# Chunk 0 of an interaction network built on the chip instead of through DRAM, with a stacked last tile and a reordered start

### What is the reference?

```python
e = stack([tbl_f[ids[:, f]] for f in range(39)], axis=1)      # 2048 x 39 x 16, f32
xk = e
for W, b in ((w0, b0), (w1, b1), (w2, b2)):                   # 39x39x128, 39x64x128, 39x64x128
    z = relu(einsum('bhd,bkd,hks->bsd', e, xk, W) + b)
    # layers 0 and 1: the first 64 of z are the next xk, the other 64 go to the output; layer 2: all
logit = concat(outputs, axis=1).sum(-1)                       # 2048 x 256
h = relu(concat([logit, dense_ctx]) @ W_top1 + b_top1)        # 272 -> 512
y = relu(h @ W_top2 + b_top2) @ W_top3                        # 512 -> 256 -> 1
```

### What does the change do?

Chunk 0 no longer goes through DRAM. VectorE places its five lookups (`place`), TensorE gathers them into columns by matmuls with selection matrices, ScalarE and VectorE split the columns into a high and a low half stacked on the partitions (`x0_two`), and matmuls with picking matrices (`spread`) repeat them into PSUM as the layer 0 pairs, and as `xh` tiles that ScalarE copies to SBUF (`fill`). The weights are loaded by SyncE in eight pieces, with waits between them, ahead of the loads of chunk 1; those of layer 2 are split after layer 1 of chunk 0. GpSimd looks up 15 columns ahead instead of 20 and then one beside each of the first 16 subtractions. The last tile of layers 1 and 2 holds field 39 in both halves of the partitions: `high` is zero in the lower half there, so `low` holds the whole product below and the remainder above, and two short matmuls (with `w_high` and `w_low`) take the place of three. The split tiles are the last of a part instead of the first. In `sequence`, for chunks 1 and 2, the first half of layer 2 of the chunk before stands ahead of layer 0 of the next chunk. ScalarE reads out layer 1 of chunk 0 before the first high half of layer 1 of chunk 1. The warm-up is 24 matmuls of 128 columns instead of 16 of 512, and 20 more stand before layer 1 of chunk 0. The top weights share the memory of `xh`, and are loaded late.

```diff
-SPLIT_TILES = [(layer, part * GT + at) for layer in (1, 2) for part in range(PARTS) for at in range(SPLIT[part])]
-WHOLE_TILES = [(layer, part * GT + at) for layer in (1, 2) for part in range(PARTS) for at in range(SPLIT[part], GT)]
+SPLIT_TILES = [(layer, (part + 1) * GT - SPLIT[part] + at) for layer in (1, 2) for part in range(PARTS) for at in range(SPLIT[part])]
+WHOLE_TILES = [(layer, part * GT + at) for layer in (1, 2) for part in range(PARTS) for at in range(GT - SPLIT[part])]
...
+FILLS = PARTS * GT // 2
...
-GATHER_FIRST = 4
-WARM = 16
+GATHER_FIRST = 15
+UNDER_WAY = [LOOKUPS, 2, 2]
+GATHER_EACH = 16
+WARM = 24
+BRIDGE = 20
...
 def sequence():
@@ -85,10 +102,11 @@
     order = [Group(0, 0, part) for part in range(len(PARTS0))]
     for c in range(CHUNKS):
         order += [Group(1, c, part) for part in range(PARTS)]
-        if c + 1 < CHUNKS:
-            order += [Group(0, c + 1, part) for part in range(len(PARTS0))]
-        if c:
-            order += [Group(2, c - 1, part) for part in range(PARTS)]
+        after = [Group(0, c + 1, part) for part in range(len(PARTS0))] if c + 1 < CHUNKS else []
+        if c in (1, 2):
+            order += [Group(2, c - 1, part) for part in range(2)] + after + [Group(2, c - 1, part) for part in range(2, PARTS)]
+        else:
+            order += after + [Group(2, c - 1, part) for part in range(PARTS if c else 0)]
     return order + [Group(2, CHUNKS - 1, part) for part in range(PARTS)]
...
+        placed = xh[:, PARTS]
+        picks = low[0:PAIRED].rearrange("p s t w -> p (s t w)")
+        pick_xh, pick_pair = picks[:, 0:TK * P], picks[:, TK * P:TK * P + (T0 + 1) * ROWS0]
...
+        fill_ps = [b[:, 0:2 * W] for b in (x0_ps, z1, xk1, z2[0], z2[1], xk2[0], xk2[1])]
+        FILL_BANK = [0, 1, 2, 3, 4, 5, 6, 0, 3, 4]
+        FIRST_FILLS = 3
+        first_pairs = late[0:ROWS0, 0:T0 * W].rearrange("p (t w) -> p t w", w=W)
...
+        def halves(part):
+            many = GT - is_stacked(part)
+            pieces = [(0, 0, 2 * part * GT, GT), (HALF, 0, (2 * part + 1) * GT, many)]
+            return pieces + [(HALF, many, 2 * part * GT + many, 1)] * (many < GT)
...
+            sp.dma_start(w0_sb[0:ROWS0], w0_fwd).then_inc(s_w0, 16)
+            sp.dma_start(w0_swapped[0:ROWS0], w0_swp).then_inc(s_w0, 16)
+            def load_stage(i, part):
+                first, last = i * SPLITS, (i + 1) * SPLITS - 1
+                if part == 0:
+                    sp.dma_start(stage[i][:, 0:GT], w12[:, first:first + GT, :]).then_inc(s_stage[i][0], 16)
+                    return
+                sp.dma_start(stage[i][:, GT:SPLITS - 1], w12[:, first + GT:last, :]).then_inc(s_stage[i][1], 16)
+                for lo in (0, HALF):
+                    sp.dma_start(stage[i][lo:lo + HALF, SPLITS - 1:SPLITS], w12[0:HALF, last:last + 1, :]
+                                 ).then_inc(s_stage[i][1], 16)
+            def load_whole(i, part):
+                at = slice(i * WHOLES + part * GT, i * WHOLES + (part + 1) * GT)
+                sp.dma_start(w_whole[:, at, :], w12[:, 2 * SPLITS + at.start:2 * SPLITS + at.stop, :]
+                             ).then_inc(s_whole[i][part], 16)
+            sp.wait_ge(s_first[0], 16)
+            load_stage(0, 0)
+            sp.wait_ge(s_w0, 32)
+            load_stage(0, 1)
+            sp.wait_ge(s_stage[0][0], 16)
+            load_whole(0, 0)
+            sp.wait_ge(s_stage[0][1], 3 * 16)
+            load_whole(0, 1)
+            sp.wait_ge(s_whole[0][0], 16)
+            load_stage(1, 0)
+            sp.wait_ge(s_whole[0][1], 16)
+            load_stage(1, 1)
+            sp.wait_ge(s_stage[1][0], 16)
+            load_whole(1, 0)
+            sp.wait_ge(s_stage[1][1], 3 * 16)
+            load_whole(1, 1)
...
-            store_x0(0)
-            for c in range(AHEAD):
+            store_x0(1)
+            for c in range(1, AHEAD):
                 load_pair0(c)
-                store_x0(c + 1)
+                sp.wait_ge(s_x0col, 1)
                 if c == AHEAD - 1:
                     sp.wait_ge(s_wlow, PIECES)
                 for part in range(PARTS):
+                    if part == PARTS // 2:
+                        store_x0(c + 1)
                     load_xh(c, part)
...
-                for n in range(some.start, min(some.stop, GATHER_FIRST * LOOKUPS)):
+                for n in range(some.start, min(some.stop, GATHER_FIRST)):
+                    if n >= LOOKUPS:
+                        pool.wait_ge(s_first[n - UNDER_WAY[n // LOOKUPS]], 16)
                     look_up(n)
-            at = GATHER_FIRST * LOOKUPS
+            at = GATHER_FIRST
             for s in range(len(SUBS)):
                 pool.wait_ge(s_high, s + 1)
+                if s == 0:
+                    pool.wait_ge(s_fillps, FILLS)
+                    pool.wait_ge(s_hzero, 1)
                 if s >= LOWS:
                     pool.wait_ge(s_lowsum, s - LOWS + 1)
                 pool.tensor_tensor(low_sub(s), prod_sub(s), high_sub(s).bitcast(F32), ALU.subtract).then_inc(s_low, 1)
-                if at < N_LOOKUPS and s % (2 * PARTS) < LOOKUPS:
+                if at < N_LOOKUPS and (s < GATHER_EACH or s % (2 * PARTS) < LOOKUPS):
...
+            def fill(i):
+                act.wait_ge(s_fillps, i + 1)
+                act.activation(xh[:, 0:PARTS].rearrange("p s t w -> p (s t w)")[:, 2 * i * W:2 * (i + 1) * W],
+                               fill_ps[FILL_BANK[i]], ACT.Copy).then_inc(s_fill, 1)
+            def split_weights(i):
+                act.wait_ge(s_stage[i][0], 16)
+                act.wait_ge(s_stage[i][1], 3 * 16)
                 act.activation(w_high[:, piece(i), :], stage[i], ACT.Copy).then_inc(s_whigh, 1)
+            act.activation(high[0:HALF, :, MAX_SPLIT, :], sel_sb[0:HALF, 0:1].unsqueeze(2).broadcast_to([HALF, HIGHS, W]),
+                           ACT.Copy).then_inc(s_hzero, 1)
+            act.wait_ge(s_x0col, 1)
+            act.activation(x0_two[:], z1[0:PAIRED, 0:W], ACT.Copy).then_inc(s_x0high, 1)
+            act.wait_ge(s_spread, 1)
+            act.activation(x0_three[0:ROWS0, 0, :], x0_ps[0:ROWS0, 0:W], ACT.Copy).then_inc(s_three0, 1)
+            for i in range(FIRST_FILLS):
+                fill(i)
+            split_weights(0)
...
             for n, g in enumerate(GROUPS):
                 if g.layer:
                     s = SUB_OF[n]
+                    if n == first_of(1, 1):
+                        activate1(0)
                     act.wait_ge(s_prod, n + 1)
                     if s >= HIGHS:
                         act.wait_ge(s_main, SUBS[s - HIGHS] + 1)
                         act.wait_ge(s_low, s - HIGHS + 1)
-                    act.activation(high_sub(s), prod_sub(s), ACT.Copy).then_inc(s_high, 1)
+                    both = SPLIT[g.part] - is_stacked(g.part)
+                    if is_stacked(g.part):
+                        act.activation(high_sub(s)[HALF:P, both, :], prod_sub(s)[HALF:P, both, :], ACT.Copy)
+                    act.activation(high_sub(s)[:, 0:both, :], prod_sub(s)[:, 0:both, :], ACT.Copy).then_inc(s_high, 1)
                 for c in range(CHUNKS):
-                    if c and n == first_of(0, c) - 3:
+                    if c and n == first_of(0, c) - (3 if c > 1 else 1):
                         copy_x0(c)
                     if n == min(last_of(0, c) + LAG, first_of(1, c) - 1):
                         activate0(c)
-                    if n == min(last_of(1, c) + LAG + 2, first_of(2, c) - 1):
+                        if c == 0:
+                            for i in range(FIRST_FILLS, FILLS):
+                                fill(i)
+                    if c == 0 and n == last_of(1, 0):
+                        split_weights(1)
+                    if c and n == min(last_of(1, c) + LAG + 2, first_of(2, c) - 1):
...
+            def place(n):
+                rows = P if n < LOOKUPS - 1 else RW * lookups(0)[-1][1]
+                dve.wait_ge(s_first[n], 16)
+                dve.tensor_tensor(placed[0:rows, n, :].rearrange("p (b d) -> p b d", d=D),
+                                  emb[0:rows, n, :].unsqueeze(1).broadcast_to([rows, RW, D]),
+                                  own_row[0:rows].unsqueeze(2).broadcast_to([rows, RW, D]), ALU.mult
+                                  ).then_inc(s_placed, 1)
...
+            for n in range(LOOKUPS):
+                place(n)
+            dve.wait_ge(s_x0high, 1)
+            dve.tensor_tensor(x0_two[HALF:PAIRED], z1[HALF:PAIRED, 0:W], x0_two[HALF:PAIRED].bitcast(F32),
+                              ALU.subtract).then_inc(s_x0low, 1)
...
-                if g.layer == 1 and g.chunk == 0 and first:
-                    pe.wait_ge(s_wzero, 2)
-                    pe.wait_ge(s_wlow, PIECES)
+                if g.chunk == 0 and first:
+                    for part in range(2):
+                        pe.wait_ge(s_whole[g.layer - 1][part], 16)
+                    pe.wait_ge(s_wlow, g.layer)
                 for at in range(many):
```

(115 more changed lines are left out.)

118 lines of the change are left out of this document (77 added, 41 removed).

### Where does the old version spend its time?

One profiled execution on the slowest core, in us unless ns is written; L12 is line 12 of the kernel. 1 busy time (PEld: TensorE's weight loads), 2 busy tenths in 40 slices (PEclk: granted clock), 3 DMA queues, 4 the chain that ended last, 5 costly groups with the idle time before them and its releaser, 6 DMA issues.

```text
span 368.9 us, 5454 instructions; the slowest of 8 cores (364.8 to 368.9 us)
## 1 busy us (share of the span) xinstructions
PE 323.0 (88%) x1884; PEld 293.7 (80%) x1884; DVE 231.5 (63%) x198; ACT 154.8 (42%) x266; POOL 276.5 (75%) x214
## 2 busy tenths in 40 slices
PE   0006478599999999999999999999999999999997
PEld 0005357499999999999999999999999999999985
DVE  1002263676777868686868686868686886868510
ACT  0021051427272727272727272727272636354313
POOL 2776046756989898989898989898989693939630
PEclk9999579699999999999999999999999999999999
DMA  3169999999999998989799989998989899800000
GB/s 100 13 172 238 231 210 229 234 230 227 229 216 232 209 215 165 226 166 225 144 225 197 220 154 226 189 234 166 223 171 227 169 223 205 189 1 2 1 2 0
DMA packets 36962, 63.99 MB, mean 173 GB/s; under 512 B 22299, under 2 KB 25980, under 8 KB 36806
## 3 DMA queue, kind: packets, MB, share of 16 engines
q1 hardware_dynamic: 33506, 59.49, 73.4%
q10 hardware_dynamic: 868, 3.48, 3.5%
q0 software_dynamic: 2560, 0.66, 3.0%
HBM read 62.58 MB, written 1.03 MB: 172 GB/s over the span
## 4 chain that ended last, share of the span: by engine, by line
PE 81%; DMA 11%; POOL 3%; issue 3%; SPq 1%; ACT 0%; DVE 0%; DVEq 0%
PE z L523 18%; PE z L513 11%; PE z L530 10%; PE z_odd L523 9%; PE z_even L523 9%; PE z_even L530 5%; PE z_odd L530 5%; PE z L542 5%; DMA xh<-x_rows 4%; DMA x_rows<-emb 3%; PE z_even L542 3%; PE z_odd L542 2%; POOL emb L329 2%; DMA emb<-in_table_dram,rows_sb 2%; DMA ids_sb<-in_ids_dram 2%
## 5 line engine op out<-in xcount | busy, mean ns | idle before, releaser
L346 POOL TENSOR_TENSOR low<-prod,high 128x768 fp32r<-128x768 f32 (+1 forms) x128 | 197.0, 1559 | 55.7 <-ACT high L415 54.8
L415 ACT ACTIVATE high<-prod 128x768 fp32r<-128x768 f32 (+1 forms) x128 | 91.2, 734 | 90.8 <-DVE prod L474 90.3
L474 DVE TENSOR_TENSOR prod<-xh,xk 128x1280 f32<-128x1280 f32 x64 | 92.0, 1482 | 35.4 <-ACT xk L368 30.2
L523 PE MATMUL z<-prod,w_whole 128*128 128x256 f32 x320 | 82.6, 390 | 8.4 <-ACT direct L368 5.8
L329 POOL DMA_INDIRECT emb<-in_table_dram,rows_sb x80 | 77.8, 972 | 15.4 <-issue 12.3
L523 PEld LDWEIGHTS z<-prod,w_whole 128*128 128x128 f32 x320 | 57.8, 196 | 14.6 <-ACT direct L368 6.0
L513 PE MATMUL z<-prod,w_sb 117*128 117x256 f32 (+1 forms) x224 | 55.8, 391 | 8.2 <-DVE prod L474 8.2
L474 DVE TENSOR_TENSOR prod<-xh,xk_odd 128x1280 f32<-128x1280 f32 x32 | 46.3, 1484 | 14.7 <-POOL low L346 7.4
L530 PE MATMUL z<-high,w_high 128*128 128x256 f32 x160 | 54.1, 363 | 0.0
L474 DVE TENSOR_TENSOR prod<-xh,xk_even 128x1280 f32<-128x1280 f32 x32 | 46.5, 1485 | 10.6 <-POOL low L346 7.4
L513 PEld LDWEIGHTS z<-prod,w_sb 117*128 117x128 f32 (+1 forms) x224 | 41.9, 197 | 13.6 <-issue 8.6
(11 more groups left out here) (63 smaller groups left out, 332.9 us busy)
## 6 DMA issues: line engine op xcount, KB each, us to landing
xh<-x_rows SPq DMA_DIRECT2D x128, 320.0 KB, 10.0
pair<-x_rows SPq DMA_DIRECT2D x48, 273.0 KB
x_three<-x_rows SPq DMA_DIRECT2D x48, 39.0 KB
emb<-in_table_dram,rows_sb POOLq DMA_INDIRECT x80, 7.8
xh<-in_w_dram ACTq DMA_DIRECT2D x2, 640.0 KB, 8.3
w_whole<-in_w_dram ACTq DMA_DIRECT2D x1, 1280.0 KB, 17.9
wt_sb<-in_W_top_dram SPq DMA_DIRECT2D x2, 512.0 KB, 14.2
x_rows<-emb SPq DMA_DIRECT2D x16, 32.0 KB, 2.9
```

The source lines that it names most:

```text
L346: pool.tensor_tensor(low_sub(s), prod_sub(s), high_sub(s).bitcast(F32), ALU.subtract).then_inc(s_low, 1)
L415: act.activation(high_sub(s), prod_sub(s), ACT.Copy).then_inc(s_high, 1)
L474: dve.tensor_tensor(prod_tiles(n), one, other.unsqueeze(1).broadcast_to([rows, many, W]), ALU.mult).then_inc(s_prod, 1)
L523: pe.matmul(acc, w_whole[:, whole_at(g.layer, g.part) + at, :], prod_tiles(n)[:, SPLIT[g.part] + at, :], start=first, stop=False)
```

### How long did it take before?

| what | value |
|---|---|
| time, median of 3 (lowest to highest) | 371.67 us (370.18 to 372.47) |
| the profiled execution: its time, its span | 370.71 us, 368.9 us |
| spans of the eight cores | 364.8 to 368.9 us |
| TensorE busy | 323.0 us (88%), 1884 matmul instructions |
| VectorE, ScalarE, GpSimd busy | 231.5, 154.8, 276.5 us |
| DMA queue 1 (SyncE and its loads) | 59.49 MB, 73.4% of 16 engines |

### Did it help?

Change in run time: -5.9%.

The changed kernel takes 349.0 us (median of 4, 346.87 to 351.35) against 370.93 for the kernel before: a ratio of 0.9411, 95% interval 0.933 to 0.9492, or 21.9 us less. A second session of six runs gave 350.87 us against 370.8, ratio 0.9442 (0.9391 to 0.9494). The profiled execution took 350.11 us; its slowest core spans 348.3 us.

The account below looks back on a forecast made before the run. TensorE, never stopping past 70 us, was taken as the bound: time is the point where that stretch begins plus the matmuls left. Sum: 371.7 - 25 (opening) - 3.7 (stacked tile) + 2 (given back) = 345 us, range 338 to 354.

Parts of the forecast that it names:

- The opening: Before TensorE's unbroken stretch: chunk 0 leaving DRAM starts layer 1 of chunk 1 at about 43-45 us instead of 68.9, 25 us won.
- The early steps: Chunk 0: ids land at 6.6 us, fifth lookup by 17, layer 0 at about 23, layer 1 at about 31 to 39.
- Weights ahead of chunk 1 until 28 to 30 us: Loads before chunk 1: all weights, 3.4 MB or 15 us at 228 GB/s, in pieces, last to about 28-30 us.
- The stacked tile: Each layer of each chunk: one short matmul fewer, 32 at 0.12 us, 3.7 us won since TensorE is the limit.
- Two microseconds given back: Late tiles of chunks 1 and 2, and GpSimd's lookups beside its first 16 subtractions, may give 2 us back.
- The rival of the prediction: Serialised weights hold chunk 1; TensorE stays at 0.83 clock for its first 100 us: 380 us; slower by over 1%, chance 0.02.
- Half of layer 2 ahead of layer 0: Order of groups: half of layer 2 standing first covers part of the wait for late tiles and GpSimd; no separate size.

### Why the prediction came out nearly right

The prediction was 345 us (range 338 to 354); the time is 349.0 and 350.87 in two sessions. The main cause of the gain is that chunk 0 no longer passes through DRAM. With chunk 0 sent back through DRAM, and the rest of the change kept, the kernel took 373.0 us against 350.9, so all of the gain hangs on it (in that order of loads). It takes 3.5 MB off the queue ahead of chunk 1, an estimated 15 us at the 228 GB/s of that queue, and a store and a load out of the chain. What made up the other 7 of those 22 us stays open.

**The opening, forecast at 25 us: measured 19.3.** This is the term that was mis-sized. The prediction put layer 1 of chunk 1 at 43 to 45 us instead of 68.9, behind all weights until 28 to 30 us and a load of chunk 1. In the changed kernel the eight cores start it at 43.20 to 49.63 us, mean 46.4; in the kernel before at 61.05 to 68.89, mean 65.5. The forecast took the start of before from the slowest core and worked out the start of after as if nothing were late, which only the quickest core does. The metric is the slowest core: in the changed kernel every core needs 298.7 to 299.5 us from that start to its end, so the spans, 342.0 to 348.3 us, follow the starts. Of the 5.7 us that are missing, 3.3 are the distance of the slowest core from the mean, and 2.4 are missing on the mean too. On the slowest core the pair tiles of chunk 1 (the operands of its layer 0) came at 38.80 us, TensorE idled 3.3 us, and layer 0 then ran at a granted clock of 0.50, the 1.2 GHz level, until 46 us; over 40 to 50 us the clock was 0.67.

**Two terms that the prediction did not have nearly cancel.** TensorE waits for ScalarE's read-out of layer 1 of chunk 0 before it can start layer 1 of chunk 1 (5.78 us idle before the change, 2.52 after), and ScalarE now does this read-out ahead of the high halves of layer 1 of chunk 1. From the first read-out of layer 0 of chunk 1 to the start of its layer 1 the slowest core takes 2.8 us, where the kernel before took 6.0: 3.1 us won. The lower clock took 3.0 us back: from the first layer 0 matmul of chunk 1 to its first read-out 6.6 us instead of 3.6. Both are read from the traces; no run put the read-out back alone. That they cancel is luck.

**The early steps, forecast too late.** Ids were taken to land at 6.6 us as before, layer 0 to start at 23 and layer 1 of chunk 0 to run from 31 to 39; they came at 2.9 and 16.8 us, and layer 1 began at 28.0. The layer 0 weights, issued beside the ids in the kernel before, now follow them on the same queue. Nothing came of the 6 us, since chunk 1 was waited for in any case.

**Weights ahead of chunk 1 until 28 to 30 us: a little too late as well, and not what chunk 1 waited for last.** The last piece was issued by 23.8 us, such pieces land in 3.1 us (median), and the DMA share was 0.49 from 20 to 30 us. The store of chunk 1 then waited for its own lookups, each of which waits for an earlier one to land, until 25.8. With those waits taken away the store went at 23.2 us on the slowest core, yet the kernel took 357.2 us, 6.4 more: lookups landed later, and on the four cores of one die a step of chunk 0 came late, for a reason that the trace does not show.

**The stacked tile, forecast at 3.7 us (32 times 0.12 is 3.8): 3.3.** With one full short matmul added for each of the 32 (the high weights times the high tile once more, a product counted twice) the kernel took 353.6 us against 350.9, and from layer 1 of chunk 1 to the end 302.1 us against 298.8, 0.10 us each. The Trainium skill, in "TensorE: Matmul & The Clock Gate", section "Wait — 56ns, not 53.3ns?", gives the start to start of warm matmuls as the columns over 2.4 GHz plus about 2.5 ns, by which 256 columns would be an estimated 0.109 us; the trace shows 0.12 between two starts.

**Two microseconds given back: about right.** From layer 1 of chunk 1 to the end a core needs 298.8 us instead of 300.4 (medians), 1.6 less, where the stacked tile alone saves 3.3; so 1.7 are given back. TensorE was busy for 17.99 us of the 20 from 70 to 90, where it was busy for all 20 before, and its waits for GpSimd's low halves there sum to 2.0 us, GpSimd having a lookup beside each early subtraction. Cores that start early pay it as those that start late do, so it does not eat what is won at the start.

**The lower clock did not decide the time.** With 14 dummy matmuls ahead of layer 0 of chunk 1 the granted clock was 1.00 from 40 to 50 us on the slowest core, and layer 0 to layer 1 of chunk 1 took 6.4 to 6.5 us on every core instead of 6.4 to 9.5; the time stayed at 351.3 us against 350.9. The 3.3 us of dummies held up cores that had nothing to wait for, and layer 1 of chunk 1 started at 46.5 us on the mean, against 46.4 and 46.9 without them. What the better clock is worth without that delay stays open.

**The rival of the prediction, no gain and a clock of 0.83 for 100 us, 380 us:** chunk 1 came 19.3 us sooner, and the low clock held from 40 to 60 us only (0.67 and 0.85).

**Half of layer 2 ahead of layer 0, said to cover part of a wait: it does, on cores that start early.** With the old order a core needs 302.7 us (median) from layer 1 of chunk 1 to the end instead of 298.8; only the one that starts last loses nothing. As the slowest core sets the time, the kernel took 351.64 us, between 0.8 and 2.6 us more, too little to read beside the 1.9 us between the two sessions of the changed kernel.

**What else would have moved the start.** In the kernel before, issuing the weights as soon as the ids landed, into a queue that was nearly empty, gave 6.9 us by one line (363.93 us against 370.8).

### What carries over to other kernels?

A kernel whose main part runs without a gap is won at its opening: list what each transfer there waits for, look for a stretch in which the queue is empty, and move bytes into it or out of the chain. Work out the new start for the slowest core and not for an undisturbed one: 3.3 of the 5.7 us missed here are the distance between the slowest core and the mean. Read the start of a stage and the time behind it on every core: the two together separated effects of 2 to 4 us that the kernel's time hid. An experiment that puts an instruction back has to keep its shape, and dummy work that is to fill a wait delays every core that has none.

### What did the runs show of the hardware?

A matmul of 64 rows among ones of 128 cost 0.44 us instead of 0.10: 14.0 us for 32 of them, with 0.21 us from the start of the one before to its own and 0.31 from its start to the next, where full ones stand 0.12 apart. The Trainium skill, in "TensorEngine Tiling (Array Packing)", section "Key Properties", says "Changing tiling mode (not just tile) drains the TensorE"; the gaps on both sides agree with that, but no run here took the mode and the row count apart.

Fifteen small lookups issued 1.2 us apart beside the weights landed in 8.5 us (median) instead of 4.0 for paced ones. The kernel took 6.4 us more, with the four cores of one die late in a step that needs none of the later lookups: a ScalarE instruction came 11.5 us after the matmuls whose result it reads. The cause is open.

A TensorE idle for 3.3 us came back at a granted clock of 0.50, the 1.2 GHz level, for 6 us, and 0.67 over 10 us. The stage that it was in took 9.5 us instead of 6.5. With matmuls in that gap the clock stayed at 1.00.

Eight cores with the same program reached the same point 6.4 us apart (43.20 to 49.63 us) in an opening that waits for DMA, and 7.8 us apart in the kernel before (61.05 to 68.89). Which core is last changes from one profile of the changed kernel to the next: core 4 at 49.63 us, then core 5 at 50.24.
